# A four-layer decoder kernel: weighing cut in two column halves, hash groups of four, three and one tiles, chains of two, two and four tiles

**Profiler page.** How to read it: one execution, slowest core, us unless ns; L and a number is a source line. 1 busy time by engine, 2 the same in 40 slices (tenths; PEclk the granted TensorE clock), 3 DMA queues, 4 the chain that set the end, 5 groups by cost and what they waited for, 6 DMA issues and landing times. The chain is left out here.

```text
span 5392.1 us, 98761 instructions
## 1 busy us (share of the span) xinstructions
PE 4117.5 (76%) x37627; PEld 1555.8 (29%) x37627; DVE 3548.3 (66%) x9738; ACT 2665.4 (49%) x3551; POOL 773.0 (14%) x990
## 2 busy tenths in 40 slices
PE   4966899944699999999964899999997865562215
PEld 2333344433222222222243222222223533231102
DVE  5544666667788888888445888888872366764213
ACT  2522566643256666666712788888883021121001
POOL 0000000001100000000002000000000005777772
PEclk9977999977689999999976799999998887786657
DMA  0021000042401113111004221221101400000000
GB/s 15 1 82 24 12 13 12 5 162 89 162 20 31 30 26 84 30 34 30 6 7 134 62 41 42 41 42 42 41 22 17 150 34 10 13 14 13 13 13 8
DMA packets 141955, 219.48 MB, mean 41 GB/s; under 512 B 52533, under 2 KB 106900, under 8 KB 139354
## 3 DMA queue, kind: packets, MB, share of 16 engines
q1 hardware_dynamic: 96994, 184.66, 12.8%
q0 software_dynamic: 20480, 10.53, 1.3%
q10 hardware_dynamic: 24008, 17.98, 1.1%
HBM read 160.78 MB, written 52.28 MB: 40 GB/s over the span
## 5 line engine op out<-in xcount | busy, mean ns | idle before, releaser
L1770 ACT ACTIVATE probs<-ps 128x1024 f32<-128x1024 f32 x1632 | 1593.1, 1024 | 442.1 <-PE ps L1710 436.9
L1825 DVE CUSTOM_DVE_ANT_0 junk<-ps,mask 128x512 bf16<-128x512 f32 (+1 forms) x1664 | 1039.2, 668 | 127.1 <-PE ps L1664 89.1
L1726 PE MATMUL ps<-probs,vstack 128*18 128x512 f32 x6528 | 875.7, 600 | 0.0
L1664 PE MATMUL ps<-kturned,qturned 49*64 49x512 bf16 (+3 forms) x5178 | 791.1, 391 | 57.2 <-DVE maxima L1825 21.7
L1825 DVE CUSTOM_DVE_ANT_0 junk<-ps,nothing 128x512 bf16<-128x512 f32 (+1 forms) x1080 | 670.1, 657 | 131.5 <-PE ps L1664 131.3
L3480 POOL DMA_INDIRECT line<-table,index x640 | 618.2, 966 | 565.4 <-DVE index L3873 370.8
L1710 PE MATMUL ps<-qturned,kturned 53*64 53x512 bf16 x6528 | 626.3, 395 | 21.1 <-ACT probs L1770 13.6
L1664 PEld LDWEIGHTS ps<-kturned,qturned 49*64 49x64 bf16 (+1 forms) x5178 | 217.0, 103 | 876.9 <-issue 412.3
L1695 PE MATMUL ps<-maskT,split 64*128 64x512 bf16 x1632 | 321.3, 384 | 2.6 <-DVE maxima L1825 2.5
L1710 PEld LDWEIGHTS ps<-qturned,kturned 53*64 53x64 bf16 x6528 | 186.6, 104 | 414.1 <-issue 254.2
L3616 PE MATMUL ps<-ident,attended 128*128 128x128 f32 x8 | 3.8, 475 | 388.3 <-DVE attended L3897 388.3
(11 more groups left out here) (735 smaller groups left out, 5372.7 us busy)
## 6 DMA issues: line engine op xcount, KB each, us to landing
vstack<-values_heads SPq DMA_DIRECT2D x128, 229.5 KB, 4.9
mask_raw<-in_mask_BxSxS_if SPq DMA_DIRECT2D x8, 3202.0 KB, 17.7
kturned<-keys_parts SPq DMA_DIRECT2D x384, 54.0 KB
kturned<-keys_parts SPq DMA_DIRECT2D x384, 48.0 KB
table<-lines SPq DMA_DIRECT2D x51, 256.0 KB
line<-table,index POOLq DMA_INDIRECT x640, 2.3
keys_parts<-parts SPq DMA_DIRECT2D x24, 384.0 KB, 2.7
kapart<-keys_apart SPq DMA_DIRECT2D x160, 48.0 KB
```

What stands on the lines that cost most here:

```text
L1664: last = nc.tensor.matmul(ring(e)[part, 0:hi - lo], qturned[rows, h % 3, m * P + part.start:m * P + part.stop], src, start=True, stop=True ...
L1726: last = nc.tensor.matmul(k.ps[at:at + PAIR, 4, :], vstack[:, h % 2, first, t, :], probs[:, (h * KT + t) % slots, first, :], start=(t < 2) ...
L1770: nc.scalar.activation(probs[:, u % slots].rearrange("p b n -> p (b n)"), k.ps[:, bank:bank + 2, :].rearrange("p b n -> p (b n)"), ACT.Exp ...
L1825: nc.vector.tensor_tensor_reduce(junk[:, bank_of[e], 0:hi - lo], ring(e)[:, 0:hi - lo], lost, 1.0, -3.0e38, ALU.subtract, ALU.max, maxima[ ...
```

**Old kernel.**

| stretch or item | before |
|---|---|
| median of three runs | 5405.81 us |
| profiled execution, its time and its span | 5394.09 us, 5392.1 us |
| plain cross, 3200 to 3600 us: PE, DVE, ACT busy, clock granted | 375.90, 333.07, 347.50 us, 1.00 |
| plain cross, 3600 to 4000 us: the same | 376.59, 330.08, 348.25 us, 1.00 |
| last stage, 4850 to 5297 us: PE, DVE, POOL busy, clock granted | 87.65, 104.94, 340.38 us, 0.59 |
| after the gathers, 5297 to 5392 us: PE, DVE, ACT busy, clock | 68.19, 42.75, 23.76 us, 0.84 |
| last store of the context sides issued, first instruction of the plain cross | 2955.79, 2963.40 us |
| first load of keys in the plain cross issued | 2968.14 us |

**Computes.**

```python
x = x + _L2_xattn_ref(_layernorm(x), ctx, mask_BxS2_bk0, ...)   # 16 heads of 8, 6404 keys, one mask per key
x = x + _L3_attn_ref(_layernorm(x), ...)    # 4 layers of a retention with a decay, each with a small MLP
x = x + _L3_xattn_ref(ctx, ctx, _layernorm(x), mask_BxS2_if0, ...)
    # per query and head: 5 positions, keys and values taken from the two nearest rows, softmax over the 5
x = x + _L3_ffn_ref(_layernorm(x), ...)

def _L3_ffn_ref(x, W1, b1, W2, b2):         # 8 experts of 512, two for each token, chosen by a hash
    h = jnp.mod(x_flat[:, :TOP_K].sum(axis=1).astype(jnp.int32), E)
    sel = jnp.stack([h, jnp.mod(h + 1, E)], axis=1)
    def step(acc, params):
        e, W1e, b1e, W2e, b2e = params
        w = jnp.any(sel == e, axis=1).astype(x.dtype) / TOP_K
        y = jnp.maximum(x_flat @ W1e + b1e, 0.0) @ W2e + b2e
        return (acc + w[:, None] * y, None)
```

**Modification.** The plain cross makes the scores of one unit, the pieces that follow it, and half of the weighing (256 of 512 columns) at a time, where it made the scores of two units and one whole weighing. Of the pieces that ScalarE takes, all are now those of the second head. The plain cross's context sides leave their output tiles allocated, and the waits for their stores are now in the cross, before its first loads. The chains run over two, two and four tiles, the third after one post, and the hash groups hold four, three and one tiles, with the post of tile 7 between the last two.

```diff
-COPIED = {0: 0, 4: 1, 6: 0, 10: 1}
+COPIED = {0: 1, 4: 1, 6: 1, 10: 1}
...
     for g in range(HALVES * KT // 2):
-        out += [("scores", 2 * g)] + spread[2 * g] + [("behind_weighing",)] + late.pop(g, []) + spread[2 * g + 1] + [("behind_scores",)]
+        then = late.pop(g, [])
+        if by_unit:
+            for u in range(2):
+                out += [("scores", 2 * g + u)] + spread[2 * g + u] + [e + (u,) for e in then if e[0] == "weigh"]
+            out += [e for e in then if e[0] != "weigh"]
...
+    by_unit = maskT is None
...
+                cols = slice(BANK // 2 * e[3], BANK // 2 * (e[3] + 1)) if by_unit else slice(0, BANK)
...
                         at = 32 * (2 * first + t % 2)
-                        last = nc.tensor.matmul(k.ps[at:at + PAIR, 4, :], vstack[:, h % 2, first, t, :],
-                                                probs[:, (h * KT + t) % slots, first, :],
-                                                start=(t < 2), stop=(t >= KT - 2), skip_group_check=True)
+                        last = nc.tensor.matmul(k.ps[at:at + PAIR, 4, cols], vstack[:, h % 2, first, t, :],
+                                                probs[:, (h * KT + t) % slots, first, cols],
+                                                start=(t < 2 and cols.start == 0), stop=(t >= KT - 2), skip_group_check=True)
...
+            if outer is None:
+                for sem, count in keys_there + values_there:
+                    sp.wait_ge(sem, count)
...
+                if h == 0:
+                    for sem, count in there[0]:
+                        sp.wait_ge(sem, count)
                 keys(h, 0)
...
-WIDTHS = [2, 3, 3]
-STARTS = [0, 2, 5]
+WIDTHS = [2, 2, 4]
+STARTS = [0, 2, 4]
+GROUPS = ((0, 4), (4, 3), (7, 1))
...
-    out = [("chain", 0), ("chain", 1), ("post", 0), ("post", 1), ("chain", 2), ("post", 2), ("post", 3)]
-    for half in range(CHUNKS_OF_T):
+    out = [("chain", 0), ("chain", 1), ("post", 0), ("chain", 2), ("post", 1), ("post", 2), ("post", 3)]
+    for half in range(len(GROUPS)):
         out.append(("prepare", half))
         for e in range(HASHED):
             out.append(("expert", (half, e)))
-            if half == 0 and e % 2 == 1:
+            if half == 0 and e in (1, 3, 5):
                 out.append(("post", CHUNK + e // 2))
         out.append(("finish", half))
+        if half == 1:
+            out.append(("post", NT - 1))
...
-                    nc.tensor.matmul(k.ps[:, c, :], hw1[:, e, c * P:(c + 1) * P], hTc[:], start=True, stop=True).then_inc(tensor_done, 1)
+                    nc.tensor.matmul(k.ps[:, c, 0:wide], hw1[:, e, c * P:(c + 1) * P], hTc[:, 0:wide], start=True, stop=True).then_inc(tensor_done, 1)
```

More of the change, by code:

```diff
@@ L1175, in _, with leaving, context_sides @@
             nc.vector.tensor_scalar(ap, ap, factor, None, ALU.mult).then_inc(done, 1)
-def context_sides(k, ctxT, wk, wv, bk, bv, joins=0):
+def leaving(s, joins):
+    return (s.sb("parts", [P, 3, 3, BANK], BF16), s.sb("vall", [P, H // 2, 2, KT, 2, HD + 1]),
+            s.sb("apart_parts", [P, 2, 2, BANK], BF16) if joins else None)
+def context_sides(k, ctxT, wk, wv, bk, bv, joins=0, outer=None):
     nc = k.nc
@@ L1184, in context_sides @@
         rest = s.sb("rest", [P, 3, BANK])
-        parts = s.sb("parts", [P, 3, 3, BANK], BF16)
-        vall = s.sb("vall", [P, H // 2, 2, KT, 2, HD + 1])
+        parts, vall, apart_parts = outer or leaving(s, joins)
         if joins:
             apart = s.sb("apart", [P, 2, BANK])
-            apart_parts = s.sb("apart_parts", [P, 2, 2, BANK], BF16)
         leave = {5: 0, 9: 24, len(groups) - 1: 40}
@@ L1209, in context_sides @@
         apart_stored = [s.sem(f"apart_stored{i}") for i in range(2)]
+        keys_there = [(parts_stored[i], 16 * ((len(groups) - i + 2) // 3)) for i in range(3)]
+        keys_there += [(apart_stored[i], 16 * ((joins - i + 1) // 2)) for i in range(2) if joins]
+        values_there = [(values_stored, 16 * len(leave))]
         block = s.block()
@@ L1326, in _ @@
                                  vall[:].rearrange("p h a t b d -> p (h a) t (b d)")[:, :, first:last, :].rearrange("p h t d -> p h (t d)")).then_inc(values_stored, 16)
-            for i in range(3):
-                sp.wait_ge(parts_stored[i], 16 * ((len(groups) - i + 2) // 3))
             if joins:
                 apart_out(joins - 1)
-                for i in range(2):
-                    sp.wait_ge(apart_stored[i], 16 * ((joins - i + 1) // 2))
-            sp.wait_ge(values_stored, 16 * len(leave))
+            if outer is None:
+                for sem, count in keys_there + values_there:
+                    sp.wait_ge(sem, count)
+    return keys_there, values_there
 def soft_ends(k, masked):
@@ L1434, in both_of, with programme @@
     return [[("piece", h, i), ("piece", h, i + 1)] for i in range(first, last, 2)]
-def programme():
+def programme(by_unit):
     n = len(pieces())
@@ L1456, in programme, with cross @@
     for g in range(HALVES * KT // 2):
-        out += [("scores", 2 * g)] + spread[2 * g] + [("behind_weighing",)] + late.pop(g, []) + spread[2 * g + 1] + [("behind_scores",)]
+        then = late.pop(g, [])
[3 more added lines that the diff above has]
+            out += [e for e in then if e[0] != "weigh"]
+        else:
+            out += [("scores", 2 * g)] + spread[2 * g] + [("behind_weighing",)] + then + spread[2 * g + 1] + [("behind_scores",)]
     for g in sorted(late):
-        out += late[g]
+        for e in late[g]:
+            out += [e + (u,) for u in range(2)] if by_unit and e[0] == "weigh" else [e]
     return out
-def cross(k, q, out, mask8=None, maskT=None):
+def cross(k, q, out, mask8=None, maskT=None, there=((), ())):
     nc = k.nc
@@ L1467, in cross @@
     slots = 6
-    steps = programme()
+    by_unit = maskT is None
+    steps = programme(by_unit)
     ring_at, last_piece, bank_of, use_of, uses = {}, {}, {}, {}, [0] * OPENING
@@ L1595, in _ @@
                     apart(h)
+                if h == 0:
+                    for sem, count in there[1]:
+                        sp.wait_ge(sem, count)
                 values(h)
@@ L1715, in weigh @@
             def weigh(e):
-                _, h, i = e
+                h, i = e[1:3]
                 ts = range(2 * i, min(2 * i + 2, KT))
[L1718 to L1722, removed]
+                cols = slice(BANK // 2 * e[3], BANK // 2 * (e[3] + 1)) if by_unit else slice(0, BANK)
+                if cols.start == 0:
+                    if i == 0:
+                        pe.wait_ge(values_loaded[h % 2], 64 * (h // 2 + 1))
+                        if h:
+                            pe.wait_ge(sums_taken, h)
+                    pe.wait_ge(probs_ready, h * KT + ts[-1] + 1)
                 for t in ts:
@@ L1725, in weigh @@
                         at = 32 * (2 * first + t % 2)
-                        last = nc.tensor.matmul(k.ps[at:at + PAIR, 4, :], vstack[:, h % 2, first, t, :],
-                                                probs[:, (h * KT + t) % slots, first, :],
-                                                start=(t < 2), stop=(t >= KT - 2), skip_group_check=True)
-                last.then_inc(weighed, 1)
+                        last = nc.tensor.matmul(k.ps[at:at + PAIR, 4, cols], vstack[:, h % 2, first, t, :],
+                                                probs[:, (h * KT + t) % slots, first, cols],
+                                                start=(t < 2 and cols.start == 0), stop=(t >= KT - 2), skip_group_check=True)
+                if cols.stop == BANK:
+                    last.then_inc(weighed, 1)
             def add_up(e):
@@ L1742, in _ @@
             whole, quarters = [slice(0, P)], [slice(0, 64), slice(64, P)]
-            parts = quarters if maskT is None else whole
+            parts = quarters if by_unit else whole
             for e in steps:
@@ L1747, in _ @@
                 elif e[0] == "behind_weighing":
-                    parts = whole if maskT is not None else quarters
+                    parts = whole
                 elif e[0] == "behind_scores":
@@ L1751, in _ @@
                 elif e[0] == "scores":
-                    for u in (e[1], e[1] + 1):
+                    for u in range(e[1], e[1] + (1 if by_unit else 2)):
                         if maskT is not None:
@@ L1780, in ahead @@
                 nc.scalar.activation(twins[:, twin[e] % TWINS, :], ring(e), ACT.Relu).then_inc(ring_free[bank_of[e]], 1)
-            following = 1
             for e in steps:
                 if e[0] == "scores":
[L1785 to L1791, removed]
+                    for u in range(e[1], e[1] + (1 if by_unit else 2)):
+                        exponentials(u)
                 elif e in twin:
@@ L1796, in _ @@
                     nc.scalar.copy(qturned[:, e[1] % 3, :], ring(e).bitcast(BF16)[:, 0:BANK]).then_inc(ring_free[bank_of[e]], 1)
-                elif e[0] == "weigh" and e[2] == WEIGHS - 1:
```

(68 more changed lines are left out.)

**Outcome.** New time over old: 0.9841, so faster.

The changed kernel takes 5314.97 us (median of four runs, 5312.18 to 5320.05), the kernel before 5405.78 us in the same comparison (5388.31 to 5406.35). The ratio is 0.9841, with an interval of 0.9819 to 0.9862. The profiled executions have spans of 5392.1 us before and 5315.3 us after, 76.8 us apart.

A forecast was written before the change was run, and what follows sets the result against it. GpSimd's gathers bound the last stage; in the plain cross no engine is full and ScalarE waits for TensorE. Gains of 46 (last group), 42 (cross) and 7 us (moved waits) sum to 95: 5311 us, range 5262 to 5360.

The forecast's parts named there:

- The last group: Last stage, behind the final gather: one tile left in the last hash group gives 43 to 51 us back, 46 in the sum.
- The two deadlines: Last stage: third chain due at 4890 us, estimated done at 4871; group of three finished near 5295 us, as last rows land.
- The chains: Last stage: chains of two, two and four tiles, with no gain of their own in the sum.
- The plain cross: Plain cross: half weighings, one unit at a time, hand ScalarE scores evenly; 42 us back, 10 to 80 possible.
- The slow way: Plain cross: doubled weighing instructions add 0.3 us per two units, 120 us; late chain adds 10: 5440 us; slower 0.03.
- The opening: Start of the plain cross: store waits moved there let its memsets overlap the last stores, 7 us back.

**Why the prediction came out right, and where its steps missed.**

The forecast was 5311 us, 95 us less than before. 5314.97 us were measured, 90.8 less than the 5405.78 us of the kernel before in the same comparison. The main cause of the gain is the last hash group: with the groups of four, three and one alone, in a kernel otherwise as before, the time fell from 5395.0 to 5343.0 us (ratio 0.9908), and the last part, behind the last gather, from 95.6 to 43.1 us. The rest is the plain cross, 32.9 us in the two traces, and 5.3 us at its opening.

- **The last group.** The prediction said that GpSimd's gathers fill the stage, that what stands behind them is on the path, and that a last group of one tile gives 43 to 51 us back, 46 in the sum. The mechanism held: 640 gathers still run without a pause, and 52.5 us came back. The term was 6 us too small, and its parts don't match what was seen. The way from the last gather to the first expert's product became 11.6 us shorter (29.4 to 17.7), where the prediction counted 8 for the end of the first group: the preparation of the last group, for one tile in place of four, shrank as well, and the sum left that out. The eight experts took 59.2 us before and 19.9 after, not 55 and 17; an expert of one tile took 0.89 + 0.89 = 1.78 us at the full clock, less than the 2.1 estimated, but the first groups took 1.71 us each at the low clock, behind TensorE's wait. And 1.5 us came back behind the last expert, which the sum didn't have.
- **The two deadlines.** The prediction feared that the chain of four tiles would be late, and had it done 386 us behind the first gather (4871 against 4484.6). It took 398.3, with the gathers of tile 4 due at 406. The estimate was 12 us short, but nothing waited. The group of three was to be done just as the last rows land; it was done at 5256 us, 16 us ahead of the last gather.
- **The chains.** The prediction gave them no gain, and they have none: with the old chains in the changed kernel the gathers and the last part together took 854.9 us, with the new ones 857.9. The whole kernel took 5301.64 us with the old chains, 13 us less than with the new ones; why isn't known, and most of the difference stands ahead of the first masked cross, where the two programs do the same.
- **The plain cross.** The prediction said that ScalarE runs dry while TensorE does pieces and a whole weighing between two scores, and that halves, one unit at a time, would hand it its scores evenly: 42 us back. 32.9 came back. The step on the cause missed in part. ScalarE's wait for scores, which was to shrink, hardly moved: 63.4 us in 800 before and 61.9 after. What went is its wait for its own pieces, 28.2 us to none, and that ahead of its copies of the sums, 7.4 to 1.0. The prediction also left out the choice of ScalarE's pieces, a one-line change that decides the sign: with the old choice in the new order the plain cross took 1094.4 us, against 1028.7 with the new and 1061.6 before. In the old order the choice is worth nothing (1063.2). So three things go together: scores by the unit (1090.7 us without), weighings in halves (1149.0 without) and the choice of pieces (1094.4 without); take away any one, as it was done here, and the plain cross is slower than before the change.
- **The price of halving.** The slow way named in the prediction, a fixed part of 0.3 us for two units, 120 us in all, is real but smaller. In the changed kernel a half weighing starts at 3600.10 us and the next scores at 3600.66, 0.56 us; a whole one before started at 3601.89 and the next pieces at 3602.87, 0.98 us. Two halves are thus 0.14 us dearer, at most 57 us over 408 pairs of units; with the scores of two units together and the new choice of pieces, the plain cross was 27.5 us longer with halves than with whole weighings. No run shows the 0.3 us.
- **The opening.** 7 us were forecast for waits that overlap the last stores, 5.3 us came: the first loads of keys wait for the stores now, and TensorE's first piece still waited 9.0 us for a load (8.0 before). No run has the moved waits alone, but from the first value product of the context sides to the first exponential the five kernels with them took 114.3 to 117.0 us, the three without 119.2 to 120.7.

That the total came within 4 us is in part luck. Of the terms, the last part gave 6 us more and the plain cross 9 us less, the opening 2 less, and the gathers took 3 us longer. The changed kernel also lost 11.1 us ahead of everything that the change touches, so the two profiled executions differ by 76.8 us only, 18 less than forecast. The measured 90.8 us rest on a median before that was some 10 us higher than in two later series of the same kernel (5395.0 and 5397.86 us).

**What to carry to other kernels.**

Where a stage is filled by an engine that nothing can shorten, look at what stands behind its last result, and cut the last batch of work small: the small batch needn't be efficient, it only has to be all that is left. Where three engines share few banks, count the order of the requests and not only their number: taking away any one of three changes turned a gain of 33 us into a loss of 29 to 87, and one of them, the only one tried alone, was worth nothing by itself. So reorderings of this kind have to be tried together as well as alone. And check the slack of each deadline before moving work onto it: the chain of four tiles spent about 95 us of it, and no run shows a gain for that.

**What wasn't expected.**

The eight profiled executions part in two sets ahead of everything that differs between them. Four kernels with chains of two, two and four tiles load the fold matrix of the masked cross at 1432.0, 1433.5, 1433.2 and 1436.6 us; four with two, three and three at 1418.0, 1416.2, 1418.1 and 1417.0 us. The chains are in the last stage, from 4300 us on. The two sets part early: the last copy of the sums of the first attention starts at 309.8 to 316.4 us in the four with the new chains and at 299.3 to 304.9 us in the four with the old ones. In the first attention, 240 to 300 us, these windows (us, busy and instructions of PE, PEld, DVE, ACT, POOL, then the granted clock, DMA share and GB/s) are of the changed kernel and of the one with the chains back:

```profile
240.00:300.00 60.00, 55.49 (x345) 21.70 (x351) 22.85 (x46) 31.96 (x65) 0.00 (x0) 0.84 0.00 1
```

```profile
240.00:300.00 60.00, 57.13 (x385) 21.39 (x377) 22.76 (x46) 32.69 (x69) 0.00 (x0) 0.94 0.00 1
```

The granted clock is lower in the first, with part of the stretch at the level of 1.2 GHz, and fewer matmuls get through. But the kernel before had 0.86 there and still reached the later landmark with the early set, so the clock of this stretch isn't the whole of it. Whether the size or place of the program's code, or chance, sorts the eight wasn't tried. It matters for small differences: the 13 us between the changed kernel and the one with the chains back are of this size.

A switch from a weighing to scores or pieces costs TensorE a gap, and halving doubles the number of switches. The rows of one half weighing, in two cuts of the timeline:

```profile
3600.10 0.13 PEld L1749 LDWEIGHTS ps<-probs,vstack 128*18 128x18 f32 x8 [0.30 <-ACT probs L1794]
...
3600.33 0.40 PE L1749 MATMUL ps<-probs,vstack 128*18 128x256 f32 x4
```

The second four matmuls of the eight start 0.23 us behind the first four, and the weight load of the scores (53 rows) 0.33 us behind the second: 0.10 us more. The Trainium skill says in "TensorE: Matmul & The Clock Gate", section "Part 3: Packing small matmuls — row/col tiling", that a weight load overlaps with matmuls in flight only when its row group differs. That fits the gap at the switch, where the scores' weights are loaded 0.56 us behind the start of the half weighing and not ahead of it. It doesn't fit the inside of the weighing: all eight weight loads, of all 128 rows, lie between 3600.10 and 3600.24 us, while the first matmuls, of the same 128 rows, run from 3600.10 to 3600.50 us by their records. So the rule isn't shown to be the reason of the gap.
